# Part of the pair-interaction products computed in three float32r passes

### What does this kernel compute?

```python
row, col = _pair_indices(40)              # 780 pairs i < j
p = x[:, row, :]                          # x: (1024, 40, 128), gathered
q = x[:, col, :]
z = jnp.einsum('bnd,end,bne->bn', p, kernel, q)   # kernel: (128, 780, 128)
h = jnp.concatenate([z, dense_ctx], axis=1)       # (1024, 796)
h = jnp.maximum(h @ W_top1 + b_top1, 0.0)         # 512
h = jnp.maximum(h @ W_top2 + b_top2, 0.0)         # 256
y = h @ W_top3
```

### Which lines change?

Of the 195 units, 50 (every fourth from 26 to 87, every third from 88 to 188) are computed from parts in float32r: high of `xT` times high of `k`, high times low, low times high, accumulated in the same bank. ScalarE writes the high parts by a copy into float32r tiles (`k_high` eight units ahead of the unit it sums; `xT_high` from the same PSUM bank as `xT`), GpSimd subtracts them from the originals for the low parts. Of the 50 units 49 are one product, unit 46 has several. The raw ring falls from 56 to 48 units, and `ACT_SHARE` from 62 to 51, by which ScalarE sums 95 units where it summed 115. GpSimd's gathers from field 12 on stand one by one between the low parts, in order of unit. Twelve of the 25 field groups get high and low parts.

```diff
+F32R = mybir.dt.float32r
...
 LOAD_SIZES = [2] * 8 + [8] * ((UNITS - sum([2] * 8) - 3) // 8) + [1] * 3
-RAW = 56
+RAW = 48
 IN_FLIGHT = 2
 RING = 6
+SPLIT_RANGES = ((26, 88, 4), (88, 189, 3))
+SPLITS = 5
+SPLIT_LEAD = 8
+LOW_LEAD = 7
+GATHER_EVERY = 3
 MISC_BANK, H1_BANK, Y_BANK = 6, 7, 0
 L2_BANKS = (5, 4)
 FIELD_SLOTS = 12
...
 Z_LAG = 10
 BLOCK_LAG = 4
-ACT_SHARE = 62
+ACT_SHARE = 51
 ACT_FROM = 7
...
 ACT_SUMS = act_units()
+SPLIT_UNITS = [u for r in SPLIT_RANGES for u in range(*r)]
 def by_dve_through(u):
     return sum(not a for a in ACT_SUMS[:u + 1])
...
 def transposed_before(g):
     lead = X_LEADS[0] if GROUPS[g][-1] < FIRST_FIELDS else X_LEADS[len(GROUPS[g])]
     return max(first_use(g) - lead, transposed_before(g - 1) if g else 0, 0)
+def gathered_before(f):
+    return GATHER_EVERY * (f - GATHERS_FIRST + 2) if f >= GATHERS_FIRST else -UNITS
+def fields_of(units):
+    return {j for u in units for _, j in unit_pairs(u)}
+def x_is_split(g):
+    return bool(fields_of(SPLIT_UNITS) & set(GROUPS[g]))
+def x_splits_through(g):
+    return sum(x_is_split(v) for v in range(g + 1))
+def split_needs(u):
+    return max(g for g in range(len(GROUPS)) if fields_of([u]) & set(GROUPS[g]))
 def block_pairs_end(q):
...
         x = sb("x", [PART, FIELDS, EMBED])
         xT = sb("xT", [PART, FIELD_SLOTS, PART])
+        xT_high = sb("xT_high", [PART, FIELD_SLOTS, PART], F32R)
+        xT_low = sb("xT_low", [PART, FIELD_SLOTS, PART], F32R)
         k_raw = sb("k_raw", [PART, RAW * COLS])
+        k_high = sb("k_high", [PART, SPLITS, COLS], F32R)
+        k_low = sb("k_low", [PART, SPLITS, COLS], F32R)
         h = sb("h", [PART, IN1])
         hT = sb("hT", [PART, 2, PART])
         w1 = sb("w1", [PART, BLOCKS, OUT1])
...
         ident_ready = sem("ident_ready")
         misc_filled = sem("misc_filled")
         x_ready = sem("x_ready")
+        x_high_ready = sem("x_high_ready")
+        x_low_ready = sem("x_low_ready")
+        k_high_ready = sem("k_high_ready")
+        k_low_ready = sem("k_low_ready")
         block_ready = sem("block_ready")
         dots_ready = sem("dots_ready")
         multiplied = sem("multiplied")
...
             nc.gpsimd.affine_select(out=ident[:, :], in_=ident[:, :], compare_op=ALU.not_equal, fill=1.0,
                                     base=0, pattern=[[-1, PART]], channel_multiplier=1).then_inc(ident_ready, 1)
             pool.wait_ge(ids_loaded, 16)
-            for f in range(FIELDS):
+            def gather(f):
                 c = gather_after(f)
                 if c is not None and (f == GATHERS_FIRST or c > gather_after(f - 1)):
                     pool.wait_ge(k_loaded[c], 16)
...
                     bass.IndirectOffsetOnAxis(ap=idx[:, f:f + 1].bitcast(U32), axis=0)
                 ).then_inc(gathered[f], 16)
+            def low_of_fields(g):
+                f, fields = field_slot(GROUPS[g][0]), len(GROUPS[g])
+                pool.wait_ge(x_high_ready, x_splits_through(g))
+                nc.gpsimd.tensor_tensor(xT_low[:, f:f + fields, :].rearrange("p f b -> p (f b)"),
+                                        xT[:, f:f + fields, :].rearrange("p f b -> p (f b)"),
+                                        xT_high[:, f:f + fields, :].bitcast(F32).rearrange("p f b -> p (f b)"),
+                                        ALU.subtract).then_inc(x_low_ready, 1)
+            def low_of_unit(n):
+                pool.wait_ge(k_high_ready, n + 1)
+                nc.gpsimd.tensor_tensor(k_low[:, n % SPLITS, :], raw_cols(SPLIT_UNITS[n]),
+                                        k_high[:, n % SPLITS, :].bitcast(F32), ALU.subtract).then_inc(k_low_ready, 1)
+            work = sorted([(gathered_before(f), 0, f) for f in range(FIELDS)]
+                          + [(transposed_before(g) + 1, 1, g) for g in range(len(GROUPS)) if x_is_split(g)]
+                          + [(u - LOW_LEAD, 2, n) for n, u in enumerate(SPLIT_UNITS)])
+            for _, kind, n in work:
+                if kind == 0:
+                    gather(n)
+                elif kind == 1:
+                    low_of_fields(n)
+                else:
+                    low_of_unit(n)
         @block.scalar
         def _(act):
             def drain_misc(m):
...
                 act.wait_ge(misc_filled, m + 1)
                 if kind == 0:
                     f, fields = field_slot(GROUPS[n][0]), len(GROUPS[n])
-                    nc.scalar.activation(xT[:, f:f + fields, :].rearrange("p f b -> p (f b)"),
-                                         bank_cols(MISC_BANK, 0, fields * PART), ACT.Copy).then_inc(x_ready, 1)
+                    source = bank_cols(MISC_BANK, 0, fields * PART)
+                    nc.scalar.activation(xT[:, f:f + fields, :].rearrange("p f b -> p (f b)"), source,
+                                         ACT.Copy).then_inc(x_ready, 1)
+                    if x_is_split(n):
+                        nc.scalar.activation(xT_high[:, f:f + fields, :].rearrange("p f b -> p (f b)"), source,
+                                             ACT.Copy).then_inc(x_high_ready, 1)
                 else:
                     rows = min(PART, IN1 - n * PART)
                     if n >= 2:
...
                                                 accum_out=h[:, DENSE + p:DENSE + p + 1])
                 last.then_inc(act_summed, 1)
-            drained = 0
+            def high_of_unit(n):
+                u = SPLIT_UNITS[n]
+                act.wait_ge(k_loaded[load_of(u)], 16)
+                if n >= SPLITS:
+                    act.wait_ge(dots_ready, SPLIT_UNITS[n - SPLITS] + 1)
+                nc.scalar.activation(k_high[:, n % SPLITS, :], raw_cols(u), ACT.Copy).then_inc(k_high_ready, 1)
+            drained = rounded = 0
             for u in range(UNITS):
                 if ACT_SUMS[u]:
                     while drained < len(MISC) and MISC[drained][0] <= u:
                         drain_misc(drained)
                         drained += 1
+                    while rounded < len(SPLIT_UNITS) and SPLIT_UNITS[rounded] - SPLIT_LEAD <= u:
+                        high_of_unit(rounded)
+                        rounded += 1
                     sum_unit(u)
             for m in range(drained, len(MISC)):
                 drain_misc(m)
...
                     _, kind_before, before = MISC[m - 1]
                     if kind_before == 1:
                         pe.wait_ge(block_ready, before + 1)
+                    elif x_is_split(before):
+                        pe.wait_ge(x_high_ready, x_splits_through(before))
                     else:
                         pe.wait_ge(x_ready, before + 1)
                 if kind == 0:
...
                 for g in range(len(GROUPS)):
                     if first_use(g) == u:
                         pe.wait_ge(x_ready, g + 1)
+                if u in SPLIT_UNITS:
+                    s = SPLIT_UNITS.index(u)
+                    pe.wait_ge(x_low_ready, x_splits_through(split_needs(u)))
+                    pe.wait_ge(k_low_ready, s + 1)
                 for n, pairs, j in segments(u):
                     start, stop = n * EMBED, (n + pairs) * EMBED
-                    last = nc.tensor.matmul(bank_cols(bank(u), start, stop), xT[:, field_slot(j), :],
-                                            raw_cols(u, start, stop), start=True, stop=True)
+                    out = bank_cols(bank(u), start, stop)
+                    if u in SPLIT_UNITS:
+                        high, low = k_high[:, s % SPLITS, start:stop], k_low[:, s % SPLITS, start:stop]
+                        nc.tensor.matmul(out, xT_high[:, field_slot(j), :], high, start=True, stop=False)
+                        nc.tensor.matmul(out, xT_high[:, field_slot(j), :], low, start=False, stop=False)
+                        last = nc.tensor.matmul(out, xT_low[:, field_slot(j), :], high, start=False, stop=True)
+                    else:
+                        last = nc.tensor.matmul(out, xT[:, field_slot(j), :], raw_cols(u, start, stop),
+                                                start=True, stop=True)
                 last.then_inc(dots_ready, 1)
             pe.wait_ge(ident_ready, 3)
```

### What did one profiled run look like?

One profiled execution on the slowest core, in us unless ns is written; L12 is line 12 of the kernel. 1 busy time (PEld: TensorE's weight loads), 2 busy tenths in 40 slices (PEclk: granted clock), 3 DMA queues, 4 the chain that ended last, 5 costly groups with the idle time before them and its releaser, 6 DMA issues.

```text
span 213.5 us, 3095 instructions; the slowest of 8 cores (206.8 to 213.5 us)
## 1 busy us (share of the span) xinstructions
PE 190.7 (89%) x570; PEld 95.4 (45%) x570; DVE 162.2 (76%) x762; ACT 144.3 (68%) x953; POOL 38.7 (18%) x47
## 2 busy tenths in 40 slices
PE   0169829995989999999999999999999999999985
PEld 0045305442436544554445454454544544544463
DVE  0019734897475989888989979898799899899963
ACT  2022543796574698869886968859968979689740
POOL 5772552250533123302100000000000000000000
PEclk9999996999699999999999999999999999999999
DMA  5999799999999999999999999999999998300000
GB/s 64 268 239 241 203 297 283 310 338 314 328 296 327 338 322 327 322 324 340 321 351 321 335 328 319 335 338 328 292 319 344 336 301 355 107 2 0 2 0 3
DMA packets 8065, 56.13 MB, mean 263 GB/s; under 512 B 1872, under 2 KB 2385, under 8 KB 5230
## 3 DMA queue, kind: packets, MB, share of 16 engines
q1 hardware_dynamic: 6766, 53.31, 77.0%
q0 software_dynamic: 1280, 2.62, 5.3%
HBM read 55.93 MB, written 0.00 MB: 262 GB/s over the span
## 4 chain that ended last, share of the span: by engine, by line
PE 71%; DMA 24%; ACT 1%; DVE 1%; issue 1%; SPq 0%; DVEq 0%
PE psum L417 65%; DMA k_raw<-kernels 24%; PE psum L399 3%; PE psum L377 1%; ACT psum L305 1%; PE psum L444 1%; DVE psum L331 1%; PE psum L391 1%; PE psum L384 0%; PE psum L451 0%; DVE psum L324 0%; ACT hT L297 0%; SPq L245 0%; DVE l2T L351 0%; DVE l1T L346 0%
## 5 line engine op out<-in xcount | busy, mean ns | idle before, releaser
L417 PE MATMUL psum<-k_raw,xT 128*128 128x512 f32 (+3 forms) x440 | 177.4, 557 | 2.2 <-DMA k_raw<-kernels 2.2
L305 ACT ACTIVATE psum<-psum 128x128 f32<-128x128 f32 x460 | 120.5, 262 | 40.9 <-DVE psum L324 40.6
L417 PEld LDWEIGHTS psum<-k_raw,xT 128*128 128x128 f32 x440 | 80.1, 197 | 81.8 <-issue 73.3
L331 DVE SCALAR_TENSOR_TENSOR psum<-psum,x 128x128 f32<-128x128 f32 x320 | 82.9, 327 | 33.9 <-PE psum L417 33.5
L324 DVE TENSOR_TENSOR psum<-psum,x 128x512 f32<-128x512 f32 x115 | 81.8, 716 | 12.0 <-PE psum L417 10.8
L305 ACT ACTIVATION_READ_ACCUMULATOR psum<-psum 128x1 f32 x460 | 85.6, 186 | 0.0
L279 POOL DMA_INDIRECT x<-tbl,idx x40 | 37.9, 947 | 63.7 <-DMA k_raw<-kernels 53.8
L331 DVE DVE_READ_ACCUMULATOR psum<-psum,x 128x1 f32 x320 | 45.9, 144 | 0.0
L377 PE MATMUL psum<-ident,x 128*128 128x128 f32 x39 | 9.7, 303 | 17.4 <-DMA x<-tbl,idx 16.0
L291 ACT ACTIVATE xT<-psum 128x128 f32<-128x128 f32 (+2 forms) x25 | 8.1, 326 | 19.0 <-PE psum L377 19.0
L377 PEld LDWEIGHTS psum<-ident,x 128*128 128x128 f32 x39 | 5.7, 152 | 27.5 <-issue 19.9
(11 more groups left out here) (11 smaller groups left out, 3.4 us busy)
## 6 DMA issues: line engine op xcount, KB each, us to landing
k_raw<-kernels SPq DMA_DIRECT2D x22, 2048.0 KB, 14.1
k_raw<-kernels SPq DMA_DIRECT2D x8, 512.0 KB, 5.6
w<-W SPq DMA_DIRECT2D x6, 256.0 KB, 13.8
k_raw<-kernels SPq DMA_DIRECT2D x3, 256.0 KB, 2.7
x<-tbl,idx POOLq DMA_INDIRECT x40, 8.2
w<-W SPq DMA_DIRECT2D x1, 512.0 KB, 12.3
w<-W SPq DMA_DIRECT2D x1, 56.0 KB
idx<-ids SPq DMA_DIRECT2D x1, 20.0 KB, 2.0
```

What stands on the lines that cost most here:

```text
L305: last = nc.scalar.activation(products, products, ACT.Copy, accum_out=h[:, DENSE + p:DENSE + p + 1])
L331: last = nc.vector.scalar_tensor_tensor(dots, dots, 1.0, x[:, i, :], ALU.mult, ALU.mult, accum_out=h[:, DENSE + p:DENSE + p + 1])
L417: last = nc.tensor.matmul(bank_cols(bank(u), start, stop), xT[:, field_slot(j), :], raw_cols(u, start, stop), start=True, stop=True)
```

### How long did it take before?

| | value |
|---|---|
| time, median of 3 | 214.24 us (213.82 to 241.23) |
| the profiled execution: its own time | 215.67 us |
| its span on the slowest core | 213.5 us (cores 206.8 to 213.5) |
| PE / DVE / ACT / POOL busy | 89% / 76% / 68% / 18% |
| pair matrices, queue q1 | 53.31 MB, 77.0% of 16 engines |

### What happened to the run time?

The kernel now needs 1.2% less time.

| | before | after |
|---|---|---|
| time, median of 12 runs | 214.51 us (213.38 to 241.23) | 212.99 us (209.91 to 218.17) |
| ratio to before, 95% interval | | 0.988 (0.984 to 0.993) |
| the profiled execution: its own time | 215.67 us | 212.91 us |
| its span on the slowest core | 213.5 us | 210.9 us |
| VectorE starts unit 40 | 60.4 us | 65.2 us |

A forecast was written before the change was run, and what follows sets the result against it. TensorE bounds from 53 to about 206 us; relieved of 9.9 us, it yields the bound to VectorE, capping the gain near 7 us. Sum: 214.2 - 7 + 1.5 = 208.7 us, range 203.5 to 215.

The forecast's parts named there:

- a gain above 2%: Whole kernel: faster by over 2%, chance 0.54, against 0.32 for within 2% and 0.14 for slower by over 2%.
- The gain behind the start-up: Stretch after the last wait for a load: 9.9 us less on TensorE, capped near 7 us by VectorE.
- The two terms beneath: After the last load wait: 0.215 us saved per split unit on TensorE, and VectorE capping the gain near 7 us.
- The saving per split unit: On TensorE: three float32r passes of 0.215 us take 0.645 us against 0.86, saving 0.215 us per unit.
- The cap from VectorE: Bounded stretch: sums taken over add 5.5 us to VectorE, 146 us against TensorE's 143, capping the gain near 7 us.
- the forecast of three nearly equal engines: Bounded stretch after the change: VectorE 146 us, ScalarE 144, TensorE 143, sharing six banks.
- the 1.5 us allowed for roundings that wait for a load: Just behind 53 us: a rounding in ScalarE's order can wait for a load not landed; 1.5 us added.
- GpSimd is idle later and its subtractions should fit: GpSimd, later in the kernel: its subtractions should fit in idle time; no time was added for them.
- The strongest way to the other side: TensorE: a float32r pass costs 0.43 us, a split unit 1.29; 46 add 20 us, about 234 us in total.

### Why the kernel gained 1.2%, and where the prediction went wrong

The prediction was 208.7 us, a gain of 5.5; the kernel takes 212.99 against 214.51 us, and by the ratio of the runs, 0.988, the gain is 2.5 us. The direction was right, and the time lies between the 203.5 and 215 us that it named, but it leaned to a gain above 2% (chance 0.54), and the gain stayed below. In short: the 46 units in three float32r passes that come late save 7.2 us, and the four early ones (units 26 to 38) lose 4.8 us of that again, because GpSimd makes their low parts in an order in which work needed at once stands behind work that waits for a later load. Times of a unit below are those at which VectorE starts on it, medians over the cores of a profiled execution.

**The gain behind the start-up was sized right in sum, partly by luck.** The forecast was 9.9 us off TensorE, cut to 7 by VectorE, and the stretch from unit 40 to unit 194 fell from 140.8 to 133.6 us. The two terms beneath were both off, and their errors met. The saving per split unit was estimated at 0.215 us, with a float32r pass at half a record of a float32 unit, 0.215 us; a pass takes 0.232 us, three take 0.70 against 0.86, and 46 splits times 0.16 us is 7.4, not 9.9. The cap from VectorE, which was to hold the gain to 7, was not what set it. The prediction priced the sums at 1.11 us and the multiply at 0.72, and took VectorE's busy time of 18.4 in 20 us as work that cannot shrink; back to back, a summed unit takes 1.00 us and a multiply 0.59, because the records of the instructions overlap. The chain of the kernel before already had a multiply at that price:

```profile
59.05 0.60 DVE psum L324
```

With one of the three passes left out and all other work kept, the stretch became shorter still, 128.0 to 130.5 us on the cores at full clock, so three passes on TensorE were still the limit. That was 3.1 to 5.6 us of a possible 10.7, and VectorE and ScalarE were then busy for 20.00 of 20 us in the fullest stretch: the forecast of three nearly equal engines was right, the order of the first two was not.

**The step that failed is the start-up: the 1.5 us allowed for roundings that wait for a load, together with "GpSimd is idle later and its subtractions should fit", which put the subtractions at nothing.** The start-up, up to unit 40, took 4.8 us longer (65.2 against 60.4 us), and measured from the landing of unit 40's own load it took 6.6 us longer (9.4 against 2.8). This is the main cause of the small gain. With the first four splits (units 26, 30, 34 and 38) taken back and the other 46 kept, that distance was 4.1 us on every core, where it was 7.7 to 11.8 by core with all 50, and the kernel took 208.35 us, 0.974 of the time before (0.960 to 0.988), which is where the prediction had put the changed kernel. In that kernel the roundings still wait for loads in ScalarE's order, and its distance is 1.3 us above that of the kernel before: a wait of the kind that the prediction named is about as large as it allowed. The rest, which it had at nothing, is GpSimd's order and what followed from it.

**What those four cost was mostly order, not work.** GpSimd is busy for half of the span. But it takes its work in a fixed order, and so does ScalarE, and the parts stand seven and eight units ahead. While loads of eight units set the pace, such a lead reaches into a load that has not landed, and whatever stands behind it waits too: unit 30 had its data at 41.8 us and was multiplied at 52.95, because the low part of its field stood behind the low part of unit 34, which waited for the load that landed at 50.3. Putting the fields' low parts one place ahead took the distance from 9.4 to 5.9 us and the ratio to the kernel before from 0.988 to 0.978. Issuing the gathers six units earlier alone brought no gain (ratio 1.000), but on top of the first edit it took the distance to 4.1 us, the same as without the four splits.

**A part of the loss is TensorE's clock.** After the long waits the granted clock fell from 2.4 to 1.2 GHz for a while on half of the cores. On the slowest core TensorE had been busy for 5.85 us of the stretch from 44.0 to 54.3 us before it fell, and six records of float32 products then took 4.29 us in place of 2.58; its two stretches at the lower clock cost about 3.6 us on the chain, an estimate from its rows. The four cores of the changed kernel that kept 2.4 GHz from 50 to 68 us started unit 40 at 8.1 us (median) behind its load, the other four at 10.9. Against 2.5 us in the kernel before, order and work thus cost about 5.5 us on a core at full clock, and the lower clock, with the longer waits of these cores, some 3 more where it came. With the four splits taken back, or with both edits of GpSimd's order together, no core fell to the lower clock from 50 to 68 us. On cores at full clock the first edit took the distance from 8.1 to 4.8 us, and the earlier gathers on top of it to 4.1.

**A shorter lead is no cure.** With rounding and low part of the early units allowed no earlier than the first unit of the same load, nothing waited for a load ahead of need, yet the kernel took 212.44 us where the kernel before took 214.24. The row of rounding (0.53 us), subtraction (1.27 us) and product then lies bare behind ScalarE's sums. With rounding alone moved, to three units ahead for the first four, the kernel could not finish at all: unit 34's rounding would stand behind unit 30's sum on ScalarE, that sum waits for unit 30's product, the product for the low part of its field, and this stands on GpSimd behind the low part of unit 34, which needs the rounding. The Trainium skill, "GPSIMD Engine Reference", section "4.1 Engine selection", puts GpSimd at about twice VectorE's time for an elementwise operation with two inputs. The nearest pair in the trace agrees roughly: 1275 ns for GpSimd's subtraction of 512 columns from SBUF against 726 ns for VectorE's multiply of as many, one input in PSUM, 1.8 times.

**The strongest way to the other side did not come.** A float32r pass at the price of a float32 record, 0.43 us, would have added 20 us; the pass took 0.232. GpSimd's subtractions did not slow VectorE either: its instructions took 324 and 726 ns on average, before 327 and 716. The same page of the Trainium skill, section "1. Specifications", names contention on the shared interface for VectorE instructions in a two-port mode or with two SBUF inputs; VectorE's instructions here have one input in PSUM, and these numbers agree.

What stays open: with both edits of GpSimd's order the total did not improve on the first alone (210.17 and 209.84 us), because the stretch behind unit 40 grew from 134.1 to 136.6 us, with chains through loads and the roundings that wait for them. How much of that is the smaller ring and how much the plain rate of the loads was not tried. Nor is it shown how much of the 1.3 us that remain without the four early splits is the rounding's wait, and how much the smaller ring or the late gathers.

### What carries over to other kernels?

Where one engine makes something ahead of time for another in a fixed order, price the order and not only the busy time: look at each item that stands in front, and ask what it waits for in the stretch where loads set the pace. A lead in units that crosses the border of a load turns into a wait for a load that nobody needs yet, and everything behind it on that engine inherits the wait; put the small, urgent pieces in front, and start such a scheme only once the loads are ahead. Compare such waits on cores at the same clock: a wait that empties TensorE can cost a second time, by the lower clock behind it.

### What did the runs show of the hardware?

A float32r product of 128x128 by 128x512 follows the one before it after 0.232 us at the full granted clock, while a float32 product of the same shape takes 0.86 us in two records. So three passes save a fifth (0.16 of 0.86 us), not a quarter. At 1.2 GHz a pass took 0.43 us. The record of the first pass shows 733 ns on average and those of the two behind it 398 and 399 ns, though the chain steps by 0.23 us: the records overlap, and only the steps of the chain give the price. VectorE's records of 726 and 324 ns likewise overlap, to steps of 0.59 us and 0.25 us.
